# Row buffers doubled, half of the turned expert slots kept on chip, spilled slots spread

## What was changed

Buffers: `ys`, `yb` and `y1` become four (in `shared`, buffers 2 and 3 serve rows 2 and 3 alone; in the second ffn, row stores 0 and 1 are issued ahead of the last row load). ScalarE issues the loads of the small constants `ngm`, `b1s` and `brt`, and the bias rows are made after the first four rows' statistics. In `experts`, turned slots 3 to 15 are written once, into the second halves of the 28 inner tiles, which are empty while h = 0 runs; they are neither stored to `xt` nor loaded back, and h = 1 goes through them right after slots 36 to 38. The 11 spilled inner slots are no longer 28 to 38 but those with s % 7 in (3, 6), and their loads are issued in step with them. The load of `wv` waits for slot 18 of the second product in place of slot 14. No matmul, transpose or activation is added or taken away.

```diff
-A2_ORDER = [36, 37, 38] + list(range(36))
-SPILLS = [[s for s in range(NS) if s >= NRES], [s for s in A2_ORDER if s >= NRES]]
+KEPT = list(range(3, 16))
+A2_ORDER = [36, 37, 38] + KEPT + [0, 1, 2] + list(range(16, 36))
+NK = 3 + len(KEPT)
+SPILLED = [s for s in range(NS) if s % 7 in (3, 6)]
+SPILLS = [SPILLED, [s for s in A2_ORDER if s in SPILLED]]
+RANK = {s: r for r, s in enumerate(s for s in range(NS) if s not in SPILLED)}
 NSP = NS - NRES
+assert len(SPILLED) == NSP
 COLLECT = [(0, 6), (6, 5), (11, 5)]
...
     return A2_ORDER if h else list(range(NS))
+def row_buf(j):
+    return j if j in (2, 3) else j % 2
+def before(s):
+    return s - 3 if s > 18 else s % 3
...
     ys = [at(f"ys{i}", [128, D], BF16, IN + 20 * KB + 2 * KB * i) for i in range(2)]
+    ys += [at(f"ys{i}", [128, D], BF16, IN + 56 * KB + 2 * KB * i) for i in (2, 3)]
     yTs = [at(f"yTs{i}", [128, 8, 512], BF16, IN + 32 * KB + 8 * KB * i) for i in range(2)]
...
     inn = [at(f"inn{s}", [128, 8, 128], BF16, IN + 2 * KB * s) for s in range(NRES)]
+    half = at("half", [128, NRES, 2, 512], BF16, IN)
     sp = [at(f"sp{i}", [128, 4, 128], BF16, IN + 62 * KB + KB * i) for i in range(2)]
...
     prj = at("prj", [128, 8, FP], BF16, IN + 24 * KB)
-    yb = [at(f"yb{i}", [128, D], BF16, IN + 28 * KB + 2 * KB * i) for i in range(2)]
+    yb = [at(f"yb{i}", [128, D], BF16, (IN + 28 * KB if i < 2 else ST) + 2 * KB * i)
+          for i in range(4)]
     yT = at("yT", [128, 8, T], BF16, IN + 32 * KB)
...
     wo = at("wo_s", [128, 8, D], BF16, IN + 32 * KB)
-    y1 = [at(f"y1_{i}", [128, D], BF16, IN + 48 * KB + 2 * KB * i) for i in range(2)]
+    y1 = [at(f"y1_{i}", [128, D], BF16, (IN + 48 * KB if i < 2 else ST + 4 * KB) + 2 * KB * i)
+          for i in range(4)]
     aT = [at(f"aT{i}", [128, 8, 128], BF16, IN + 52 * KB + 2 * KB * i) for i in range(2)]
...
     sig_of = {"act": act, "dve": dve}
+    def kept(s):
+        i = 2 * (s - KEPT[0])
+        return half[:, i:i + 2, 1, :]
+    def kept_block(s, k):
+        return half[:, 2 * (s - KEPT[0]) + k // 4, 1, til(k % 4)]
...
                     else:
-                        if p > 2:
+                        if p >= NK:
                             w.wait_ge(S[f"al{p % 8}"], f, p)
...
                     for k in range(8):
-                        i = e.matmul(ps[:], src[:, k, :], we[h][:, x, k, :],
+                        i = e.matmul(ps[:], kept_block(s, k) if s in KEPT else src[:, k, :],
+                                     we[h][:, x, k, :],
                                      start=(k == 0), stop=(k == 7))
...
                 for s in range(NS):
-                    if s < NRES:
+                    if s in RANK:
                         w.wait_ge(dve, "read", "ti", f, 1, s)
-                        src = inn[s]
+                        src = inn[RANK[s]]
                     else:
-                        w.wait_ge(S[f"xS{(s - NRES) % 4}"], f, h, s)
-                        src = xS[(s - NRES) % 4]
+                        n = SPILLED.index(s)
+                        w.wait_ge(S[f"xS{n % 4}"], f, h, s)
+                        src = xS[n % 4]
                     x = expert(s)
...
             src = bank16(key)[:, 0:512].rearrange("p (k m) -> p k m", m=128)
-            if s < NRES:
+            if s in RANK:
                 if h == 0 and s == 0:
...
                         w.wait_ge(S[f"xs{q}"], f, 14 + q if q < 2 else 7 + q)
-                dst = inn[s][:, 4 * h:4 * h + 4, :]
+                if h:
+                    w.wait_ge(mm, "a", f, 1, s)
+                    if RANK[s] < 2 * len(KEPT):
+                        w.wait_ge(mm, "a", f, 1, KEPT[RANK[s] // 2])
+                dst = inn[RANK[s]][:, 4 * h:4 * h + 4, :]
             else:
...
             n = "ac"[f]
-            if j > 1:
-                w.wait_ge(mm, "t", n, j - 2)
-                w.wait_ge(S[f"ys{j % 2}"], f, j - 2)
-            norm(n, j, ys[j % 2][:], xr[j % 7][:]).then_inc(*act.up("y", n, j))
+            if j > 3:
+                old = j - 2 if j > 5 else j - 4
+                w.wait_ge(mm, "t", n, old)
+                w.wait_ge(S[f"ys{j % 2}"], f, old)
+            elif f and j > 1:
+                w.wait_ge(mm, "m2", 15)
+            norm(n, j, ys[row_buf(j)][:], xr[j % 7][:]).then_inc(*act.up("y", n, j))
...
                         w.wait_ge(mm, *key)
+                        if g == 0 and fc in (12, 14):
+                            t = fc // 2 - 4
+                            w.wait_ge(mm, "t", "ac"[f], t)
+                            w.wait_ge(S[f"ys{t}"], f, t)
                         e.activation(hS[:, fc, :], bank(key), AF.Relu).then_inc(
...
                 w.wait_ge(mm, *key)
+                if s in KEPT:
+                    if s == KEPT[0]:
+                        for q in range(7):
+                            w.wait_ge(S[f"xs{q}"], f, 14 + q if q < 2 else 7 + q)
+                        w.wait_ge(mm, "ix", f)
+                        w.wait_ge(mm, "s2", f, 15, 1)
+                    e.copy(kept(s), bank16(key).rearrange("p (a m) -> p a m", m=512)).then_inc(
+                        *read_up(act, key))
+                    return
                 if s > 2:
-                    w.wait_ge(S[f"xTs{s % 3}"], f, s - 3)
-                    w.wait_ge(mm, "a", f, 0, s - 3)
+                    w.wait_ge(S[f"xTs{s % 3}"], f, before(s))
+                    w.wait_ge(mm, "a", f, 0, before(s))
                 e.copy(xT[s % 3][:], bank16(key).rearrange("p (k m) -> p k m", m=128)).then_inc(
...
             def row_b(j):
-                if j > 1:
-                    w.wait_ge(mm, "t", "b", j - 2)
-                    w.wait_ge(S[f"yb{j % 2}"], j - 2)
-                norm("b", j, yb[j % 2][:], X[j][:]).then_inc(*act.up("y", "b", j))
+                if j > 3:
+                    w.wait_ge(mm, "t", "b", j - 4)
+                    w.wait_ge(S[f"yb{j % 4}"], j - 4)
+                norm("b", j, yb[j % 4][:], X[j][:]).then_inc(*act.up("y", "b", j))
...
+        e.dma_start(out=ngm[:], in_=d_ng).then_inc(*S["ngm"].up("ngm", by=16))
+        e.dma_start(out=b1s[:], in_=d_b1).then_inc(*S["cst"].up("b1s", by=16))
+        for p in range(2):
+            e.dma_start(out=brt[32 * p:32 * p + 2, :],
+                        in_=d_br[p:p + 1, :].partition_broadcast(2)).then_inc(
+                *S["cst"].up("brt", p, by=16))
         e.preload_act_table_set("natural_log_exp_and_others")
...
             w.wait_ge(dve, "read", "ti", f, h, s)
-            e.dma_start(out=d_in[f][s - NRES][:, 512 * h:512 * (h + 1)],
+            e.dma_start(out=d_in[f][SPILLED.index(s)][:, 512 * h:512 * (h + 1)],
                         in_=sp[m % 2][:].rearrange("p a b -> p (a b)")).then_inc(
...
         def spill_in(f, h, n):
+            s = SPILLED[n]
             if n > 3:
-                w.wait_ge(mm, "b", f, h, NRES + n - 4)
+                w.wait_ge(mm, "b", f, h, SPILLED[n - 4])
             elif h:
-                w.wait_ge(mm, "b", f, 0, NS - 1)
+                w.wait_ge(mm, "b", f, 0, SPILLED[8 + n if n < 3 else 7])
             else:
-                w.wait_ge(mm, "a", f, 1, A2_ORDER[NS - 1])
-                w.wait_ge(S["sp0"], f, 2 * NSP - 2)
-                w.wait_ge(S["sp1"], f, 2 * NSP - 1)
+                w.wait_ge(mm, "a", f, 1, A2_ORDER[(32, 33, 31, NS - 1)[n]])
+            if h == 0:
+                m = 2 * NSP - 1 if n > 2 else NSP + SPILLS[1].index(s)
+                for k in (m - 1, m):
+                    w.wait_ge(S[f"sp{k % 2}"], f, k)
             e.dma_start(out=xS[n % 4][:].rearrange("p a b -> p (a b)"),
-                        in_=d_in[f][n]).then_inc(*S[f"xS{n % 4}"].up(f, h, NRES + n, by=16))
+                        in_=d_in[f][n]).then_inc(*S[f"xS{n % 4}"].up(f, h, s, by=16))
...
             w.wait_ge(S[f"xTs{s % 3}"], f, s)
-            if p < 8:
-                w.wait_ge(mm, "xt", f, (35, 36, 37, 38, 34)[p - 3])
+            if p < NK + 3:
+                w.wait_ge(mm, "a", f, 1, A2_ORDER[p - NK])
+            elif p < NK + 8:
+                w.wait_ge(mm, "xt", f, (35, 36, 37, 38, 34)[p - NK - 3])
             else:
...
         def experts(f):
-            for s in range(36):
-                w.wait_ge(act, "read", "xt", f, s)
-                e.dma_start(out=d_xt[f][s],
-                            in_=xT[s % 3][:].rearrange("p a b -> p (a b)")).then_inc(
-                    *S[f"xTs{s % 3}"].up(f, s, by=16))
-                if s - 2 >= NRES:
+            for s in range(NS):
+                if s < 36 and s not in KEPT:
+                    w.wait_ge(act, "read", "xt", f, s)
+                    e.dma_start(out=d_xt[f][s],
+                                in_=xT[s % 3][:].rearrange("p a b -> p (a b)")).then_inc(
+                        *S[f"xTs{s % 3}"].up(f, s, by=16))
+                if s - 2 in SPILLED:
                     spill_out(f, 0, s - 2)
-            for p in range(3, 8):
+            for p in range(NK + 3, NK + 8):
                 slot_in(f, p)
```

(89 more changed lines are left out.)

## The program it belongs to

```python
x = L0_attn_x                                   # [8, 2048, 1024] float32
x = x + 0.5 * ffn(layernorm(x))
x = x + attn(layernorm(x))
x = x + 0.5 * ffn(layernorm(x))

def ffn(y):                                     # routed and shared
    w, e = top_k(softmax(y @ w_router.T), 2)    # 8 experts, weights normalised
    routed = sum over the 2 experts: w * (relu(y @ w1_stack[e].T)**2 @ w2_stack[e].T)
    shared = relu(y @ ws1.T)**2 @ ws2.T         # 1024 -> 2048 -> 1024
    return shared + routed

def attn(y):                                    # linear attention, 16 heads of 64
    q, k, v = split(y @ w_qkv.T)
    qf, kf = elu(q @ proj) + 1, elu(k @ proj) + 1        # 256 features a head
    a = (qf @ (kf.T @ v)) / (qf @ kf.sum() + 1e-8)
    z = layernorm(y + a @ w_out.T + b_out) * gamma + beta
    z = z + gelu(z @ w1.T + b1) @ w2.T + b2              # 1024 -> 4096 -> 1024
    return layernorm(z) * gamma + beta
```

## Baseline

| what | us |
|---|---|
| time, median of 3 (range) | 2553.91 (2543.66 to 2786.72) |
| profiled execution, its own time | 2581.67 |
| its span, slowest core (all cores) | 2579.5 (2506.6 to 2579.5) |
| TensorE matmul busy in the span | 2026.5 (79%) |
| VectorE busy | 1034.5 (40%) |
| ScalarE busy | 915.5 (35%) |
| GpSimd busy | 349.7 (14%) |
| share of DMA in the chain that ended last | 23% |
| DMA traffic | 363.66 MB, mean 141 GB/s |

### Its profile

How to read it: one execution, slowest core, us unless ns; L and a number is a source line. 1 busy time by engine, 2 the same in 40 slices (tenths; PEclk the granted TensorE clock), 3 DMA queues, 4 the chain that set the end, 5 groups by cost and what they waited for, 6 DMA issues and landing times.

```text
span 2579.5 us, 31094 instructions; the slowest of 8 cores (2506.6 to 2579.5 us)
## 1 busy us (share of the span) xinstructions
PE 2026.5 (79%) x11234; PEld 949.6 (37%) x11234; DVE 1034.5 (40%) x1901; ACT 915.5 (35%) x1417; POOL 349.7 (14%) x421
## 2 busy tenths in 40 slices
PE   2798967597953676766568999999929999869981
PEld 1343434253421222333323444444414444535430
DVE  2699612130117007767633030211345994223034
ACT  2344334122312445545335322323215543523320
POOL 1000143000224000000123000000000003500045
PEclk9899998798976789888589999999969999989996
DMA  9821699949783219998993310102772228984697
GB/s 211 184 99 62 132 214 210 174 135 195 221 214 124 88 57 115 112 109 98 132 184 78 48 66 17 49 33 74 176 177 82 82 70 235 264 244 151 209 289 225
DMA packets 123500, 363.66 MB, mean 141 GB/s; under 512 B 16396, under 2 KB 42300, under 8 KB 111712
## 3 DMA queue, kind: packets, MB, share of 16 engines
q0 software_dynamic: 35088, 181.29, 40.2%
q1 hardware_dynamic: 88128, 176.20, 20.3%
q10 hardware_dynamic: 144, 4.19, 0.4%
HBM read 372.29 MB, written 128.97 MB: 194 GB/s over the span
## 4 chain that ended last, share of the span: by engine, by line
PE 57%; DMA 23%; DVE 9%; ACT 5%; issue 2%; another core or an unknown queue 2%; POOL 1%; SPq 0%; ACTq 0%; POOLq 0%; DVEq 0%
PE PB L424 9%; PE PB L567 9%; PE PB L555 9%; PE PB L324 7%; PE PB L404 6%; PE PB L337 6%; DMA xt<-xT 6%; PE PB L441 3%; PE PB L451 3%; DMA wqk<-wqk 2%; DMA y<-y_b 2%; PE PB L536 2%; DVE junk L614 2%; DMA eo<-ob 2%; DMA xr<-x 2%
## 5 line engine op out<-in xcount | busy, mean ns | idle before, releaser
L614 DVE SCALAR_TENSOR_TENSOR junk<-xr,wrb 128x1024 f32<-128x1024 f32 x256 | 296.4, 1220 | 26.0 <-DMA wrb<-wr 14.9
L404 PE MATMUL PB<-we,xT 128*128 x864 | 222.5, 404 | 59.1 <-ACT rl L981 32.8
L337 PE MATMUL PB<-ws,hS 128*128 128x512 bf16 x1024 | 231.1, 384 | 1.7 <-ACT hS L945 1.6
L324 PE MATMUL PB<-yTs,ws 128*128 128x512 bf16 x1024 | 227.7, 384 | 2.4 <-ACT yTs L921 2.4
L567 PE MATMUL PB<-wm,hM 128*128 128x512 bf16 x1024 | 226.5, 379 | 0.0
L555 PE MATMUL PB<-y3T,wm 128*128 128x512 bf16 x1024 | 223.3, 381 | 3.6 <-ACT xh L908 3.6
L424 PE MATMUL PB<-we,inn 128*128 x896 | 203.2, 388 | 16.2 <-ACT ob L992 14.4
L901 ACT ACTIVATE rs<-mv,ngm 128x1 f32<-128x1 f32 x80 | 23.8, 297 | 468.5 <-DVE nm L604 330.6
L764 DVE TENSOR_TENSOR rl<-rl 128x512 bf16<-128x512 bf16 x156 | 66.1, 425 | 285.9 <-ACT rl L981 285.9
L992 ACT CAST ob<-PB 128x512 bf16<-128x512 f32 x156 | 90.1, 591 | 253.6 <-PE PB L424 155.1
L601 DVE BATCH_NORM_STATS2 bst<-PB 128x6 f32<-128x512 f32 x32 | 22.4, 699 | 389.0 <-PE PB L574 336.4
(11 more groups left out here) (167 smaller groups left out, 2604.7 us busy)
## 6 DMA issues: line engine op xcount, KB each, us to landing
eo<-ob SPq DMA_DIRECT2D x156, 128.0 KB
xt<-xT SPq DMA_DIRECT2D x72, 256.0 KB
xr<-x SPq DMA_DIRECT2D x32, 512.0 KB, 4.7
we<-w1h POOLq DMA_DIRECT2D x16, 1024.0 KB, 27.7
xs<-xr SPq DMA_DIRECT2D x32, 512.0 KB, 2.9
we<-w2h POOLq DMA_DIRECT2D x16, 1024.0 KB, 31.3
X<-xs SPq DMA_DIRECT2D x32, 512.0 KB
c_w<-w2h POOLq DMA_DIRECT2D x16, 1024.0 KB, 29.0
```

Of the source, the lines that this page charges most:

```text
L324: i = e.matmul(ps[:], ws1[fc // 4][:, k, til(fc % 4)], yTs[g % 2][:, k, :], start=(k == 0), stop=(k == 7))
L337: i = e.matmul(ps[:], hS[:, fc, til(t)], ws2[fc // 4][:, fc % 4, tok(half)], start=(fc == 0), stop=(fc == 15))
L404: i = e.matmul(ps[:], src[:, k, :], we[h][:, x, k, :], start=(k == 0), stop=(k == 7))
L614: e.scalar_tensor_tensor(junk[x % 2][:], xr[j % 7][:], 1.0, wrb[:, x, :], ALU.mult, ALU.mult, accum_out=r_L[:, j, x:x + 1]).then_inc(*dve. ...
```

## Timing with the edit

Change in run time: -3.6%.

The changed kernel takes 2470.16 us (median of 10, 2448.03 to 2683.8), the kernel before, measured beside it, 2562.76 us (median of 10, 2543.66 to 2786.72). The ratio is 0.9637, 95% interval 0.9597 to 0.9676, about 93 us less. Runs in which one die had a lower granted clock (2638 us and more here) are left out of the ratio, and such runs of the experiments out of their means.

A forecast was written before the change was run, and what follows sets the result against it. The prediction took TensorE to be held by row and slot transfers, not its own work; its terms summed to 144 us, cut by a fifth to 115, so 2554 to about 2440 us, range 2395 to 2490 in 8 of 10 cases.

The forecast's parts named there:

- Second ffn, start: Start of the second ffn: four `ys` buffers and earlier stores of rows 0 and 1 start the first product sooner; 28 us.
- First ffn, start: Start of the first ffn: shorter waits for `ys` stores and row loads, soon limited by `ws2` and VectorE's logits; 15 us.
- First product, h = 0: Experts' first product, h = 0: 13 of 36 slot stores go, slots get a little faster; 22 and 10 us.
- First product, h = 1: Experts' first product, h = 1: the 27.66 us first-slot wait and bunched spill stores go; 18 and 8 us.
- Second product: Experts' second product: spreading loads bunched at the end behind gathers cuts waits of 22.2 and 11.4 us; 25 us.
- Output product: Output product: four buffers cut the 23.7 us of waits for `y_b`; 18 us.
- Values: Value stage: each tile is bound by ScalarE's order, copy then next norm, so `yb` gives nothing.
- The fifth taken off: Whole sum: 144 us cut to 115 us for transfers colliding earlier and a granted clock that may fall.

## Looking back

### Why the prediction was right in its time and wrong in two of its terms

**The main cause.** The kernel got 3.6% faster (ratio 0.9637, some 93 us) because TensorE waits less for single row and slot transfers, which were slow beside bulk weight loads or had too few buffers. It is not one place: by the medians of the stages 28 us came at the start of the second ffn, 26.9 in the output product, 29.2 in h = 1 and 18.9 in h = 0 of the two ffns. With the row buffers alone the kernel took 2511.95 and 2498.61 us beside a mean of 2556.4, 51 us less at unchanged traffic; with the experts' part alone 2492.07 to 2503.49 us, 59 us less (ratio 0.9748, 0.9596 to 0.9901). The gain is about half and half. The idea that 13.64 MB less traffic made all of it falls with the first of these; in the experts' half, traffic and waits were not separated. That the weights' loads are what slows the others shows where they are missing: with 14 of the 16 loads of w2 left out in the first ffn, h = 1 took 77.8 us in place of 101.2.

**Second ffn, start: counted 28 us, measured 28.** The first matmul comes 14.4 us after the dense part in place of 49.1, and the stage behind it is 6.7 us longer, about what the forecast set aside for VectorE's logits. Its first 40 us now run beside the weights, at a granted clock of 0.88 in place of 0.94 and with TensorE busy 37.00 us in place of 40.00; how the rest divides is open. The forecast gave part of the credit to the earlier stores of rows 0 and 1; with those put back the step stayed at 14.4 us. Only the buffers count.

**First ffn, start: counted 15 us, measured none. This step failed.** The forecast added the store of `y_a` and the row loads behind it to a gain of 15 us. The first matmul came 19 us earlier (52.2 to 33.1) and the stage ended where it did (313.8 before, 315.7 after, 312.6 with the row buffers alone). The forecast named what limits the stage, `ws2` and VectorE's logits, and still counted 15 us. When rows 4 to 6 were loaded at the start as well, the 25.1 us wait for row 4 vanished and the stage still ended at 313.0 us, as VectorE then waited 22.7 us for products that needed `ws2`, which landed at 86.6 us. It lands at that time in the kernel before too (85.2 to 87.6 us), and VectorE's logits begin near 41 us in both. An earlier start in front of transfers that land no earlier was worth nothing here; which of the two holds the stage's end is open.

**First product, h = 0: counted 22 and 10 us, measured 10.8 and 8.1.** The forecast let 13 of the 36 slot stores go and slots get a little faster beside gathers and weights that stay. The direction is right, the first ffn's size is off by a factor of two. The DMA share was still 0.93 (0.96 before). With the kept slots and the spilled slots at their old place the gain was 15.6 and 12.2 us, so the changed kernel gives 4 to 5 us of it back with the spread; that its spill stores do it is an inference.

**First product, h = 1: counted 18 and 8 us, measured 17.0 and 12.2.** The size is right, the way only in part. The forecast named a 27.66 us wait for the first slot loaded back; that is how long the transfer took, and TensorE waited 11.7 us for it. This wait is gone. The waits behind spill stores, which should have gone too, are still there, 15.8 us before and 19.6 after; TensorE was busy 80.33 us in place of 88.29, at a granted clock of 0.92 in place of 0.85. The first three rows are core 5 of the kernel before, the last core 7 of the changed one, each in its h = 1:

```profile
459.00:576.00 117.00, 88.29 (x468) 42.90 (x468) 29.90 (x79) 23.27 (x40) 4.29 (x8) 0.85 0.72 154
```

```profile
PE PB L386 <- DVE rl L764: 15.8, 5, 5.6
PE PB L404 <- DMA xT<-xt: 11.7, 1, 11.7
```

```profile
PE PB L415 <- DVE rl L807: 19.6, 3, 15.3
```

Without the spread the gain is not there: with the spilled slots at their old place the waits behind spill stores were 32.7 us, and h = 1 took 115.0 and 96.9 us in place of 101.2 and 79.7.

**Second product: counted 25 us, measured 7.7 and 3.5 in the two ffns (8 in the second in other kernels with the spread), and 4.6 lost again ahead of the values. This step failed.** The forecast read the waits for spilled slots, in total 22.2 us (15.1 of them in the first ffn) and 11.4, as bunching at the end of the product, to be ended by spreading. In the second half that worked: it shrank from 98.0 to 83.6 us, and of the 26.5 us of waits 12.0 were left. But spread loads also came into the first half, beside the loads of w2, and there a wait of 20 to 23 us for a spilled slot arose on seven cores, and one of 22.2 us for an output buffer on the eighth. Before, TensorE waited 13.9 us there (core 5), for output buffers. The first half grew from 91.8 to 98.5 us. First core 5 of the kernel before, then core 5 of the changed one, both in the first half:

```profile
PE PB L424 <- ACT ob L992: 13.9, 4, 5.0
```

```profile
PE PB L455 <- DMA xT<-in: 20.2, 1, 20.2
PE PB L455 <- DMA xS<-in: 4.2, 1, 4.2
```

What delays these transfers goes with the weights: with 14 of the 16 loads of w2 left out the first half took 69.6 us. Spilled slots at their old place did as well here as spread ones (201.8 against 202.4 us with the way to the values).

That small transfers of SyncE suffer from GpSimd's loads is in line with the Trainium skill, "DMA: Bandwidth & Descriptors", section "Issuing engines are not separate DMA queues": transfers run on the same 16 DMA engines and interleave, whichever engine started them. The trace agrees: a spill store of 128 KB, issued 14 us after eight weight loads, took 35.91 us, and without the weights no spill store was waited for.

**Output product: counted 18 us, measured 26.9.** Undersized. The forecast took the 23.7 us of waits for `y_b` alone, of which 4.6 are left; those for `wo_s` fell from 7.1 to 4.8. The stage also ran at a granted clock of 0.85, and with the waits gone at 0.94 (TensorE busy 100.08 us before, 92.35 after, in the windows of this stage):

```profile
1273.00:1404.00 131.00, 100.08 (x550) 43.66 (x547) 43.59 (x77) 56.59 (x89) 33.96 (x22) 0.85 0.74 136
```

```profile
1240.00:1342.00 102.00, 92.35 (x553) 42.42 (x551) 43.23 (x78) 56.10 (x89) 33.97 (x22) 0.94 0.89 171
```

The first row is core 5 of the kernel before, the second core 7 of the changed one. The forecast took a fifth off the sum for transfers that collide and for a clock that may fall when TensorE idles less; here it rose.

**Values: counted nothing, measured nothing** (140.3 and 140.5 us). On core 5 TensorE waits 66.5 us for ScalarE's `yb` before and 67.2 us after, so four `yb` buffers are idle room.

The sum was 144 us, cut to 115 for 2440 us. By medians of stages 107 us came, the median span fell by 91 and the time by 93, to 2470. Of the 37 us between 144 and 107 the two failed terms make some 35 and h = 0 another 13; the output product and h = 1 gave 12 back. The fifth taken off, 29 us, covered most of this. That it did is luck in part: transfers did collide in the second product and in h = 0, but the clock, its other reason, rose where the gain was large, and two terms were too small.

### What to carry to other kernels

Give a producer enough buffers that its next rows never wait for a store that sits behind bulk loads; it works without a byte less traffic where the engine starved has nothing else to wait for. Before counting a wait's length as gain, look for the transfer that ends next in that stage: a start 19 us earlier was lost where weights landed when they did. Take the wait from the engine's own row and not from the length of the transfer (11.7 and 27.66 us in h = 1). Spreading small transfers paid where a bunch of stores queued for two buffers (14 and 17 us in h = 1); for single loads beside bulk loads the stall only changed its slot.

### What the runs showed of the hardware that was not expected

A granted clock rose where waits were taken away: 0.85 to 0.94 in the output product, 0.92 to 1.00 in h = 1 without w2. TensorE was busy for 0.91 of the time in place of 0.76 in the first, and for 0.98 in place of 0.80 in the second.

In the profiles of all eight kernels of this case the value stage takes 127 to 131 us on the four cores of one die and 148 to 166 us on those of the other (before: 129.7, 129.2, 129.8, 130.8 and 150.2, 155.9, 149.8, 156.1; with the row buffers alone it is the first die that is long). On core 5 of the kernel before TensorE stands still once at the head of the stage, 28.94 us, and ScalarE's wait is put down to another core or an unknown queue. The change doesn't touch it, and its cause is open.
